# Two early loads issued from ScalarE's queue, and the key weights rounded ahead of the first tile's normalisation

**Trace summary.** The page is one execution under the profiler, slowest core; times in us unless marked ns, Lnnn a source line. Parts: engine busy times, 40 slices in busy tenths (PEclk is TensorE's granted clock), DMA queues, the critical chain, the costliest instruction groups (busy, mean ns, idle before and its releaser), DMA issues.

```text
span 152.2 us, 3206 instructions; the slowest of 8 cores (151.3 to 152.2 us)
## 1 busy us (share of the span) xinstructions
PE 140.5 (92%) x1147; PEld 112.8 (74%) x1147; DVE 109.4 (72%) x337; ACT 89.3 (59%) x238; POOL 67.0 (44%) x77
## 2 busy tenths in 40 slices
PE   6997799988999999998999999999999999999950
PEld 4776687755787767875666789999988888786830
DVE  1775889997764897669998679727958354868693
ACT  3068357979890777876898472045776426473230
POOL 0365986633565654800164166220493032360251
PEclk9999999999999999999999999999999999999997
DMA  4999970000000000079993000230003600000033
GB/s 150 158 271 326 311 232 0 0 6 0 4 0 0 0 4 4 0 233 300 266 300 152 0 4 0 69 86 6 0 4 81 126 4 0 0 0 0 0 138 138
DMA packets 5343, 12.84 MB, mean 84 GB/s; under 512 B 1080, under 2 KB 2360, under 8 KB 4944
## 3 DMA queue, kind: packets, MB, share of 16 engines
q1 hardware_dynamic: 5184, 12.32, 27.8%
q0 software_dynamic: 144, 0.33, 0.8%
HBM read 11.58 MB, written 1.06 MB: 83 GB/s over the span
## 4 chain that ended last, share of the span: by engine, by line
PE 65%; DVE 12%; ACT 10%; issue 4%; DMA 3%; POOL 2%; POOLq 1%; DVEq 0%; SPq 0%; ACTq 0%
PE s_bank L648 11%; PE t_bank L676 9%; ACT probs L800 6%; PE t_bank L648 6%; PE y_bank L542 5%; PE s_bank L504 4%; PE t_bank L513 4%; DMA x_all<-early 3%; PE y_bank L552 3%; PE t_bank L517 3%; DVE s_bank L1201 2%; PE y_bank L555 2%; PE t_bank L448 2%; PE y_bank L676 2%; PE t_bank L456 2%
## 5 line engine op out<-in xcount | busy, mean ns | idle before, releaser
L800 ACT ACTIVATE probs<-s_bank,neg_max 128x208 f32<-128x208 f32 x64 | 27.4, 441 | 13.3 <-DVE neg_max L1201 9.7
L1201 DVE CUSTOM_DVE_ANT_0 s_bank<-s_bank,mask_sb 128x208 f32<-128x208 f32 x64 | 22.0, 405 | 4.4 <-PE s_bank L504 4.4
L1091 POOL TENSOR_TENSOR wu_lo<-wu_raw,wu_hi 128x512 fp32r<-128x512 f32 x8 | 10.8, 1352 | 23.9 <-ACT wu_hi L751 15.3
L504 PE MATMUL s_bank<-kT,qT 32*64 32x208 f32 x256 | 12.9, 359 | 2.6 <-ACT probs L800 1.7
L800 ACT ACTIVATION_READ_ACCUMULATOR probs<-s_bank,neg_max 128x1 f32 x64 | 13.5, 211 | 0.0
L648 PE MATMUL s_bank<-x2T_hi,wd_hi 128*128 128x256 f32 (+1 forms) x36 | 11.9, 330 | 0.0
L648 PE MATMUL s_bank<-x2T_lo,wd_hi 128*128 128x256 f32 (+1 forms) x36 | 11.5, 319 | 0.0
L648 PE MATMUL s_bank<-x2T_hi,wd_lo 128*128 128x256 f32 (+1 forms) x36 | 11.4, 318 | 0.0
L1192 DVE COPY pT_rest<-t_bank 80x512 f32<-80x512 f32 x16 | 10.7, 671 | 0.2 <-PE t_bank L517 0.2
L676 PE MATMUL t_bank<-wu_hi,h_hi 128*128 128x512 f32 x27 | 10.7, 395 | 0.2 <-DVE h_lo L1413 0.2
L504 PEld LDWEIGHTS s_bank<-kT,qT 32*64 32x64 f32 x256 | 5.0, 129 | 7.8 <-ACT probs L800 3.6
(11 more groups left out here) (210 smaller groups left out, 400.7 us busy)
## 6 DMA issues: line engine op xcount, KB each, us to landing
wd_raw<-wd SPq DMA_DIRECT2D x1, 2304.0 KB, 11.5
wu_raw<-wu SPq DMA_DIRECT2D x1, 2304.0 KB, 18.8
w_raw<-early SPq DMA_DIRECT2D x6, 256.0 KB, 7.0
wo_raw_sb<-early SPq DMA_DIRECT2D x1, 1024.0 KB, 11.4
x_all<-early SPq DMA_DIRECT2D x3, 256.0 KB, 4.2
comb_wide<-comb_rows_dram SPq DMA_DIRECT2D x3, 256.0 KB, 4.5
out_rows<-x_all SPq DMA_DIRECT2D x3, 256.0 KB, 2.0
cs_sb<-early SPq DMA_DIRECT2D x2, 272.0 KB, 7.8
```

Of the source, the lines that this page charges most:

```text
L504: last = nc.tensor.matmul(s_bank[g][h * HALF:(h + 1) * HALF, 0:WINDOW], qT[head, r, group, at:at + HALF], kT[head, WINDOW_AT[b]:WINDOW_AT[ ...
L800: nc.scalar.activation(probs[:, c % 2, g, :], s_bank[g][:, 0:WINDOW], ACT.Exp, bias=neg_max[:, c % 2, g:g + 1], scale=-1.0, accum_out=row_ ...
L1091: nc.gpsimd.tensor_tensor(wu_lo[:, e % BUFS, :], wu_raw[:, e, :], wu_hi[:, e % BUFS, :].bitcast(F32), ALU.subtract).then_inc(wu_lo_ready, 1)
L1201: nc.vector.tensor_tensor_reduce(out=s_bank[g][:, 0:WINDOW], in0=s_bank[g][:, 0:WINDOW], in1=mask_sb[:, c // REP, :], scale=-SCALE, scalar ...
```

**Starting point.**

| what | value |
| --- | --- |
| device time, median of 3 runs | 154.23 us |
| lowest of the runs | 154.18 us |
| profiled execution: span from first to last instruction, slowest core | 152.2 us |
| spans of the 8 cores | 151.3 to 152.2 us |
| mean granted TensorE clock of the cores | 0.990 to 0.999 |
| PE busy | 140.5 us (92%) |
| DVE busy | 109.4 us (72%) |
| ACT busy | 89.3 us (59%) |
| POOL busy | 67.0 us (44%) |
| queue q1, hardware DMA | 12.32 MB, 27.8% of 16 engines |
| transfer of x rows on the chain that ended last | 3% of the span |

**Task.**

```python
# x: (2, 2048, 512); heads 16, key/value heads 4, head size 32, window 128, 16 meta keys
x = x + layernorm(attention(layernorm(x), Wq, bq, Wkv, bkv, Wo, bo))
x = x + layernorm(moe_ffn(layernorm(x), gate_w, wd, bd, wu, bu, ws_d, bs_d, ws_u, bs_u))

# attention: q = x @ Wq + bq; k, v = x @ Wkv + bkv; rotary positions on q and k;
#            softmax of the allowed scores (window or meta), times v; then @ Wo + bo
# moe_ffn:   softmax of x @ gate_w.T, top 2 of 8, normalised to the combine weights;
#            gelu(x @ wd + bd) * combine, @ wu + combine @ bu, plus the shared expert
```

**Change tried.** The loads of w_k and x1 leave SyncE's list and go to the head of ScalarE's, and ScalarE rounds the key weights before it normalises x0. The seventeen loads behind them on SyncE move up by two places. Sizes: w_k and x1 are 256 KB each, as are x_halo and x0.

```diff
@@ sync engine
             load("x0", x_all[:, 1, :], ld_x0)
             load("ident", ident[:, :], ld_eye)
             load("x_meta", x_meta[:, :], ld_meta)
-            load("w_k", w_raw[:, K_PART, :, :], ld_w[K_PART])
-            load("x1", x_all[:, 2, :], ld_x1)
             load("b_col", b_col[:, :, :], ld_bcol)
             load("cs0_0", cs[0][:, :, K_COLS[0]], ld_cs0[0])
@@ scalar engine
+            act.dma_start(w_raw[:, K_PART, :, :], piece_of(ins["early"], "w_k")).then_inc(ld_w[K_PART], 16)
+            act.dma_start(x_all[:, 2, :], piece_of(ins["early"], "x1")).then_inc(ld_x1, 16)
+            w_high(K_PART)
             normalise_in(1)
             xT_high(0)
-            w_high(K_PART)
             xT_high(1)
             xT_high(META_SET)
             normalise_in(3)
```

**Outcome.** The kernel now needs 2.4% more time.

The changed kernel takes 157.84 us (median of 4 runs, 157.61 to 158.49) against 154.25 us: a ratio of 1.024, with a 95% interval of 1.0209 to 1.027. It is slower, by 3.6 us. The medians count every run, the ratios only the fast ones: one of the four runs of the kernel before (163.05 us) and one of the five of the last experiment (173.95 us) were slow.

A forecast was written before the change was run, and what follows sets the result against it. It took latency to set the end in the first 12 us, with a shift at the start reaching the end whole. Sum: 154.23 + 0.8 - 0.12 = 154.9 us, range 153.9 to 156.1 us.

The forecast's parts named there:

- the delay of x0 by the two loads: At the start, 512 KB more beside x_halo and x0 delay x0; two cases weighed to 0.8 us lost.
- the effect of the earlier rounding: On GpSimd, the key weights' rest starts at 9.23 us, so x1's inverse root starts near 10.83 instead of 10.95: 0.12 us gained.
- Latency, and not a busy engine, sets the end in the first 12 us: First 12 us: the chain from x0 sets the end, PE is a consumer, a shift reaches the end whole.
- the cheap case: ScalarE issues the loads only behind its table load, from 2.02 us; x0 loses perhaps 0.3 us.
- the other case: ScalarE issues the loads at 0.74 us; x0 loses 0.8 to 1.6 us.
- The pause in the transfers from 4.0 to 5.25 us: Early transfers: the pause may take up some of x0's delay; with late issue and the pause filled, 154.1 us.
- The strongest way to a slower time: At the start: even sharing, x0 1.6 us late, late w_k, TensorE slowed; 3.5 us, 157.7 us; over 2% slower: 0.04.

The follow-up runs named there:

- the last experiment: Against the kernel with only the two loads moved to ScalarE's queue, ScalarE issues both only when x0 has landed; 160.18 us, ratio 1.0368.

**Why the prediction was wrong.**

The prediction was 154.9 us, with 153.9 to 156.1 us as its range and slower by over 2% at 4 in 100; the kernel took 157.84 us against 154.25. Two terms of its sum failed: the delay of x0 by the two loads, put at 0.8 us and measured at 2.5 us, and the effect of the earlier rounding, put at 0.12 us won and measured at 0.9 us lost.

The main cause: the two loads on ScalarE's queue start at the same moment as x_halo and x0 and share the transfer rate with them. Up to 6 us the slowest core moved 0.79 MB, as a core did before, but 0.36 MB of it were the key weights and x1. The variance of x0 starts at 7.93 us instead of 5.43 us there, and every step of the chain behind it starts at least as much later; from the first scores on, the kernel takes the same 134.2 us. With the loads alone moved and the rounding in its old place it took 156.88 us, so 2.7 of the 3.6 us are theirs. With only the key weights' 256 KB moved the time was 155.92 us, 1.7 us more than before, and in its fastest execution the variance of x0 began 1.3 us late. With both loads held back until x0 had landed, on the same second queue, the variance of x0 began as early as before (5.73 us at the latest): what is under way on the second queue beside x_halo and x0 is the cause. Whether the same bytes ahead of x0 on SyncE's own queue would cost as much was not run, and a fixed part for the second queue is not ruled out. The kernel with the loads held back was slow for another reason, 160.18 us, as its key weights landed at 13.0 us and x1 at 14.8 us on the slowest core.

The second cause is the order. With both loads left on SyncE's queue and only the rounding moved ahead it took 155.13 us, 0.9 us more than before. GpSimd then takes the key weights' rest right behind the inverse root of the meta rows, 0.06 us before VectorE starts to normalise those rows with that same root. VectorE's instruction lasts 1.49 us instead of 0.53 and ends 0.29 us behind GpSimd's. On the one core where VectorE started first in the kernel with the rounding alone moved, it took 0.53 us. And with GpSimd made to wait for that normalisation in the changed kernel, it took 0.53 us on all eight cores, and the first scores came 12.74 us behind the variance of x0 instead of 13.45 us; the device time, 157.57 us, was not clearly better. The Trainium skill, page "SBUF — State Buffer", section "Who interferes with whom", has the mechanism: VectorE and GpSimd share one pair of ports, a `tensor_scalar` can run in a mode that takes it, and the one that issues first keeps it for its whole instruction while the other is blocked. By that rule, the trace agrees: 1.49 us with GpSimd first, 0.53 us with VectorE first. VectorE's end 0.29 us behind GpSimd's is sooner than the 0.53 us it needs alone, so not all of its work was held.

Point by point:

- Latency, and not a busy engine, sets the end in the first 12 us, and a shift at the start reaches the end whole. Right: the first scores moved by 3.93 us and the span by 3.9 us.
- x0 loses 0.3 us if ScalarE issues behind its table load, 0.8 to 1.6 us if at 0.74 us, and the two were weighed to 0.8 us. This is the step that failed most, in three places. ScalarE issued at 0.74 us and the table load came behind, at 1.66 us, so the cheap case was not there. In the other case the size was wrong: 1.6 us was 512 KB at the 316 GB/s given for 2 to 4 us (the slices average 306), as if the rate would hold. On the slowest core it was 204 GB/s with two queues in those 2 us, and 512 KB cost 2.5 us. And one delay was taken for all cores, though the metric is the slowest of eight: against its own start before, the variance of x0 came 1.2 to 1.9 us later on four cores and 2.4 to 3.3 us later on the other four.
- The pause in the transfers from 4.0 to 5.25 us might take some of the delay up. It did fill: 213 GB/s from 4 to 6 us as the mean of the cores instead of 101. It wasn't enough: up to 6 us a core moved 0.95 MB instead of 0.79, which is 0.16 MB more for 0.52 MB brought forward, and on the slowest core nothing more.
- The rounding ahead gains 0.12 us, as GpSimd starts the key weights' rest at 9.23 instead of 9.59 us. This step failed as well. The start came as forecast, right behind the inverse root, and GpSimd was out of the way of x1's inverse root (0.03 us won). But the price of the earlier start was not seen: VectorE's normalisation of the meta rows starts in the same moment. The two instructions started 0.32 us apart in the trace of before, VectorE's first, and the forecast start of 9.23 us lay 0.04 us ahead of VectorE's 9.27. The term was +0.9 us and not -0.12.
- The strongest way to a slower time: even sharing between the queues from the start, x0 1.6 us late, ScalarE's normalisation held by late key weights, and TensorE idle and at its lower clock, 157.7 us. The sharing came true. That the number did too was luck, as its parts were others: x0's arrival was 2.5 us of it, the meta rows' normalisation, which was not in it, 0.95 us, the key weights held nothing up (rounded from 6.54 us, x0 normalised at 10.18 us), and the clock, at 0.50 from 14 to 17 us on cores 5 and 7 after two idle stretches, was 0.5 us on those cores. With the loads alone moved two cores stood at 0.50 from 10 to 13 us and lost nothing by it. With 7 more blank matmuls the clock stayed at 1.00 and the time was 157.94 us, so a share of the clock in the device time is not shown.

The Trainium skill, page "DMA: Bandwidth & Descriptors", section "Issuing engines are not separate DMA queues", says that DMAs from different engines run on the same 16 DMA engines and interleave, and that issuing from several saves only the sequencer's time. The trace agrees: the first load of either queue was used within 0.2 us of the other on all eight cores (6.35 and 6.54 us on core 5), the two queues moved 0.43 and 0.36 MB from 1.5 to 6 us on core 5, and the issue time saved, 2 x 0.42 us on SyncE, was on no path.

**What to carry to other kernels.**

In this kernel the order of the loads in one queue protected the first ones. Price a load moved to a second queue as bytes that compete, at an even share, with the one the chain waits for, and on the slowest core. Before an instruction on GpSimd is made to start earlier, look at what VectorE starts in the same moment: a lead of 0.06 us for a 1.3 us instruction of GpSimd cost VectorE 1 us.

**What was not expected of the hardware.**

- A VectorE `TENSOR_SCALAR` of 16 x 512 took 1.48 to 1.53 us when a GpSimd `TENSOR_TENSOR` of 128 x 512 had started some 0.01 to 0.06 us before it, on all eight cores of the changed kernel and on seven of the one with the rounding alone moved. It took 0.53 or 0.54 us when it was itself first, on the eighth core there and on all cores of the kernel before. GpSimd's instruction took 1.36 to 1.38 us when it started some 0.3 us into VectorE's and 1.26 to 1.28 us when it was first.
- Two queues with 512 KB each at the head made the cores differ: x0's variance starts between 6.15 and 7.93 us, where with one queue it was 4.58 to 5.43 us. In the profiled executions of the three other kernels with both loads at the head it started at 8.19 to 8.47 us on the slowest core. Why some cores get less is open; the mean rate of 1.5 to 4 us was 163 to 184 GB/s on four cores and 239 to 256 GB/s on the others.
- TensorE's granted clock stood at 0.50 for 3 us after the idle stretches on two cores, but not on cores 0 and 2 with much the same gaps (0.00 and 0.04 us busy in the same two windows on core 0). In the kernel with the late key weights it stood at 0.50 from 13 to 23 us on core 7.
- In that kernel, loads issued on the empty second queue at 5.38 us, when eight loads had been issued on the first behind x0, moved nothing until 8.5 us on core 7, and then had 0.50 of 1.09 MB up to 13 us.
